# A macaron block (network, attention, network) on eight cores: three program blocks with three norm, opening and tail sequences, against one block with them rearranged

### What does this kernel compute?

```python
def ffn(x):                       # x already normalised; 3 cycles
    gf = global_net(x.mean(axis=1, keepdims=True))      # gelu, gelu, sigmoid
    out = x
    for _ in range(3):
        tf = coupling_net(out)    # 128 -> 128 -> 64 -> 32 -> 1: gelu x3, sigmoid
        coupling = 0.1 + adaptive_range * (0.7 * gf + 0.3 * tf - 0.5) * 2.0
        o_r, o_i, p_r, p_i = split(out, 4)
        out = out + coupling * concatenate([p_r, -p_i, -o_r, o_i])
    return out

def attn(x):                      # 16 heads of width 8
    Q, K, V = proj(Wq, bq), proj(Wk, bk), proj(Wv, bv)
    for cpm, iw in 16 channels:   # cpm = cos(phase_modulators)
        scores = (Q * cpm) @ (K * cpm).T * SCALE
        scores = scores * cos(KERR * scores * scores)
        acc += softmax(scores) @ V * iw
    return (acc / 16) @ Wo + bo

x = x + 0.5 * ffn(layernorm(x))   # x: (32, 256, 128)
x = x + attn(layernorm(x))
x = x + 0.5 * ffn(layernorm(x))
```

### What was edited?

Everything is one block with one PSUM tensor. The norms no longer use ScalarE: GpSimd computes variance and minus mean of a chunk and raises the variance to the power -1/2, chunk by chunk, and rows are stored at half size (factor 2 in the first Gelu). The parameters are loaded in three parts, the first two through ScalarE's queue; the cosines are a polynomial on GpSimd. In a network tanh follows its chunk two steps after layer 1 instead of three, the context network runs on pairs of chunks, the twist is four fused operations, and the half sum is on GpSimd. In the opening the scores of batches 0 and 1 come ahead of the natural scores of 2 and 3, and the first 5 exponentials run as halves, the first halves once batches 0 and 1 are kept. The tail folds the last quarter apart and adds the output by batch. The order and number of the other exponentials is as before. Input and output are laid out tile-wise by the host.

```diff
@@ class Norm @@
-    def root(self, act, first, last):
-        t = slice(first * ST, last * ST)
-        act.wait_ge(self.moments_ready, last * ST)
-        self.nc.scalar.activation(self.std[:, t], self.moments[:, t, 1], ACT.Sqrt,
-                                  bias=self.s.eps[:]).then_inc(self.std_ready, last - first)
-    def factors(self, dve, first, last):
-        t = slice(first * ST, last * ST)
-        dve.wait_ge(self.std_ready, last)
-        self.nc.vector.reciprocal(self.rstd[:, t], self.std[:, t]).then_inc(self.rstd_ready, last - first)
-        dve.wait_ge(self.rstd_ready, last)
-        self.nc.vector.scalar_tensor_tensor(out=self.shift[:, t], in0=self.moments[:, t, 0], scalar=-1.0,
-                                            in1=self.rstd[:, t], op0=ALU.mult, op1=ALU.mult
-                                            ).then_inc(self.shift_ready, last - first)
+    def roots(self, pool, k):
+        t, nc = slice(k * ST, (k + 1) * ST), self.nc
+        pool.wait_ge(self.moments_ready, (k + 1) * ST)
+        nc.gpsimd.tensor_scalar(self.variance[:, t], self.moments[:, t, 1], LN_EPS, float(self.over ** 2), ALU.add,
+                                ALU.mult).then_inc(self.root_step, 1)
+        nc.gpsimd.tensor_scalar(self.minus_mean[:, t], self.moments[:, t, 0], -1.0, 0.0, ALU.mult,
+                                ALU.add).then_inc(self.root_step, 1)
+        pool.wait_ge(self.root_step, 2 * k + 2)
+        nc.gpsimd.tensor_tensor(self.rstd[:, t], self.variance[:, t], self.s.minus_half[:], ALU.pow
+                                ).then_inc(self.rstd_ready, 1)
     def normalise(self, eng, engine, t, done):
-        eng.wait_ge(self.shift_ready, t // ST + 1)
-        engine.tensor_scalar(self.normed[:, t, :], self.s.x[:, t, :], self.rstd[:, t:t + 1], self.shift[:, t:t + 1],
-                             ALU.mult, ALU.add).then_inc(done, 1)
+        eng.wait_ge(self.rstd_ready, t // ST + 1)
+        engine.tensor_scalar(self.rows[:, t, :], self.s.x[:, t, :], self.minus_mean[:, t:t + 1], self.rstd[:, t:t + 1],
+                             ALU.add, ALU.mult).then_inc(done, 1)
...
+    def tensor(self, pe, guard=None):
+        self.turn(pe, 0)
+        for t in range(STEPS + 2):
+            if 1 <= t <= STEPS:
+                if t == 1:
+                    pe.wait_ge(self.s.ffn_loaded, 16)
+                self.layer2(pe, t - 1)
+            if t in (2, 4):
+                self.context_matmul(pe, t // 2 - 1, 1)
+            if t >= 2:
+                if t == 2:
+                    pe.wait_ge(self.s.w4_ready, 2)
+                    pe.wait_ge(self.s.ones_set, 1)
+                    if not guard:
+                        pe.wait_ge(self.norm.moments_ready, 4 * ST)
+                self.layer4(pe, t - 2)
+            if t == 4:
+                self.context_matmul(pe, 1, 2)
+            if t < STEPS:
+                self.layer1(pe, t)
+            if t in (1, 3):
+                self.context_matmul(pe, t // 2, 0)
+            if t == 2:
+                self.context_matmul(pe, 0, 2)
+            if 1 <= t <= STEPS:
+                if t == 1 and not guard:
+                    pe.wait_ge(self.norm.moments_ready, 3 * ST)
+                self.layer3(pe, t - 1)
+            if t + 1 < STEPS:
+                self.turn(pe, t + 1)
+            if t == 5 and guard:
+                pe.wait_ge(self.g_act, 6)
+                guard.sums(pe)
...
+    def scalar(self, act):
+        nc, s, p = self.nc, self.s, self.s.params
+        self.put(act, 0, True)
+        for t in range(STEPS + 2):
+            if t >= 2:
+                u = t - 2
+                act.wait_ge(self.l3_ready, u + 1)
+                nc.scalar.activation(s.h3[0:ST * STRIP, u % 2, :], s.psum[0:ST * STRIP, self.L3, 0:P], ACT.Gelu,
+                                     bias=col(p, "b3")[0:ST * STRIP, :]).then_inc(self.h3_ready, 1)
+            if 1 <= t <= STEPS:
+                u = t - 1
+                act.wait_ge(self.l2_ready, u + 1)
+                nc.scalar.activation(s.h2[:, u % 2, :], s.psum[:, self.L2, 0:P], ACT.Gelu,
+                                     bias=col(p, "b2")).then_inc(self.h2_ready, 1)
+            if t in (2, 4):
+                self.context_act(act, t // 2 - 1, 1)
+            if t >= 2:
+                u = t - 2
+                act.wait_ge(self.l4_ready, u + 1)
+                if u >= CHUNKS:
+                    act.wait_ge(self.coef_ready, u - CHUNKS + 1)
+                nc.scalar.activation(self.th[:, u % CHUNKS, :], s.psum[:, self.L4, 0:2 * ST], ACT.Tanh,
+                                     scale=0.5).then_inc(self.tanh_ready, 1)
+            if t == 4:
+                self.context_act(act, 1, 2)
+            if CHUNKS <= t < STEPS:
+                self.put(act, t, False)
+            if t < STEPS:
+                act.wait_ge(self.l1_ready, t + 1)
+                nc.scalar.activation(s.h1[:, t % 2, :], s.psum[:, self.L1 + t % 2, 0:STEP_COLS], ACT.Gelu,
+                                     bias=col(p, "b1"), scale=2.0).then_inc(self.h1_ready, 1)
+            if t in (1, 3):
+                self.context_act(act, t // 2, 0)
+            if t == 2:
+                act.wait_ge(s.consts_ready, 3)
+                self.context_act(act, 0, 2)
+            if t + 1 < CHUNKS:
+                self.put(act, t + 1, True)
...
+    def product(self, dve, u, to, add):
+        nc, rows, coef = self.nc, self.rows_of(u), self.coef[:, u % 2]
+        dve.wait_ge(self.tanh_ready, u + 1)
+        if u >= 2:
+            self.product_done(dve, u - 2)
+        nc.vector.scalar_tensor_tensor(out=coef.rearrange("p (s t) -> p s t", t=ST),
+                                       in0=self.th[:, u % CHUNKS, :].rearrange("p (s t) -> p s t", t=ST),
+                                       scalar=self.s.ffn_consts[:, 0:1],
+                                       in1=self.base[:, u % CHUNKS, :].rearrange("p (s o) -> p s o", o=1)
+                                       .to_broadcast([P, 2, ST]),
+                                       op0=ALU.mult, op1=ALU.add).then_inc(self.coef_ready, 1)
+        dve.wait_ge(self.coef_ready, u + 1)
+        for k in range(ST):
+            out, of, plus = [x[:, k, :].rearrange("p (k q) -> p k q", k=4) for x in (to, rows, add)]
+            nc.vector.scalar_tensor_tensor(out=out[:, 0::3, :], in0=of[:, 2:0:-1, :], scalar=coef[:, k:k + 1],
+                                           in1=plus[:, 0::3, :], op0=ALU.mult, op1=ALU.add)
+            ins = nc.vector.scalar_tensor_tensor(out=out[:, 1:3, :], in0=of[:, 3::-3, :],
+                                                 scalar=coef[:, ST + k:ST + k + 1],
+                                                 in1=plus[:, 1:3, :], op0=ALU.mult, op1=ALU.add)
+        return ins
...
+    def vector(self, dve, guard=None, next_norm=None):
+        dve.wait_ge(self.s.consts_ready, 3)
+        for u in range(STEPS):
+            k = u % CHUNKS
+            if u in (0, 2):
+                self.bases(dve, u // 2)
+            if u < STEPS - CHUNKS:
+                self.product(dve, u, self.rows_of(u + CHUNKS), self.rows_of(u)).then_inc(self.rows_ready, 1)
+            else:
+                dve.wait_ge(self.half_added, k + 1)
+                self.product(dve, u, self.x_of(k), self.x_of(k)).then_inc(self.x_ready, 1)
+            if u == 4 and guard:
+                guard.flag(dve)
+            if next_norm and u >= STEPS - CHUNKS:
+                dve.wait_ge(self.x_ready, k + 1)
+                next_norm.statistics(dve, k)
+                if k:
+                    next_norm.normalise_vector(dve, k - 1)
+        if next_norm:
+            next_norm.normalise_vector(dve, CHUNKS - 1)
...
+    def half_add(self, pool, k):
+        pool.wait_ge(self.rows_ready, 2 * CHUNKS + k + 1)
+        self.nc.gpsimd.tensor_tensor(self.x_of(k), self.x_of(k), self.rows_of(2 * CHUNKS + k), ALU.add
+                                     ).then_inc(self.half_added, 1)
...
+    def tensor(self, pe, guard):
+        ffn = self.ffn
+        guard.spread(pe)
+        ffn.turn(pe, STEPS)
+        ffn.turn(pe, STEPS + 1)
+        pe.wait_ge(self.s.groups_loaded, 16)
+        self.project(pe, 0)
+        ffn.turn(pe, STEPS + 2)
+        ffn.turn(pe, STEPS + 3)
+        self.values(pe, 0)
+        self.natural_scores(pe, 0)
+        self.natural_scores(pe, 1)
+        self.project(pe, 1)
+        self.values(pe, 1)
+        self.turn_maxima(pe, 0)
+        self.scores(pe, 0)
+        self.scores(pe, 1)
+        self.natural_scores(pe, 2)
+        self.natural_scores(pe, 3)
+        self.turn_maxima(pe, 1)
+        self.scores(pe, 2)
+        self.scores(pe, 3)
+        pe.wait_ge(self.st_kept, BATCH)
...
+    def scalar(self, act, table_call):
+        ffn = self.ffn
+        ffn.put(act, STEPS, False)
+        self.nc.scalar.activation(table_call, self.s.minus_half[:, 0:1], ACT.Exp)
+        ffn.put(act, STEPS + 1, False)
+        self.high_parts(act, 0)
```

(224 more changed lines are left out.)

1443 lines of the change are left out of this document (621 added, 822 removed).

### What does the profiler show before the change?

How to read it: one execution, slowest core, us unless ns; L and a number is a source line. 1 busy time by engine, 2 the same in 40 slices (tenths; PEclk the granted TensorE clock), 3 DMA queues, 4 the chain that set the end, 5 groups by cost and what they waited for, 6 DMA issues and landing times. The chain is left out here.

```text
span 540.9 us, 8406 instructions; the slowest of 8 cores (536.5 to 540.9 us)
## 1 busy us (share of the span) xinstructions
PE 413.4 (76%) x3351; PEld 163.6 (30%) x3351; DVE 479.2 (89%) x627; ACT 487.1 (90%) x402; POOL 9.9 (2%) x23
## 2 busy tenths in 40 slices
PE   6988868967677698776768976767766766768796
PEld 4554523322222223221212322222121211114453
DVE  5687399999999999999999999999999999995346
ACT  4775399999999999999999999999999999994565
POOL 3001000000000000000000000000000000000100
PEclk9999579999999999999999999999999999999989
DMA  6000000000000000000000000000000000000001
GB/s 166 2 2 0 0 2 1 1 0 2 1 0 1 1 1 1 1 2 0 1 1 1 1 1 1 2 0 1 1 0 1 2 0 1 2 1 0 2 1 39
DMA packets 2647, 3.31 MB, mean 6 GB/s; under 512 B 176, under 2 KB 2224, under 8 KB 2608
## 3 DMA queue, kind: packets, MB, share of 16 engines
q1 hardware_dynamic: 2608, 2.77, 1.9%
HBM read 2.25 MB, written 0.52 MB: 5 GB/s over the span
## 5 line engine op out<-in xcount | busy, mean ns | idle before, releaser
L1187 ACT ACTIVATE ex<-st 128x2048 f32<-128x2048 f32 x235 | 423.5, 1895 | 0.2 <-issue 0.2
L1283 PE MATMUL att_psum<-ex,v_now 128*32 128x512 f32 x2048 | 246.0, 602 | 103.0 <-ACT ex L1187 99.5
L1283 PEld LDWEIGHTS att_psum<-ex,v_now 128*32 128x32 f32 x2048 | 54.6, 109 | 249.9 <-ACT ex L1187 170.9
L1415 DVE STREAM_TRANSPOSE turned<-att_psum 128x512 f32<-128x512 f32 x64 | 44.8, 705 | 5.0 <-PE att_psum L1283 3.8
L1396 DVE SCALAR_TENSOR_TENSOR frac<-frac,bits 128x2048 f32<-128x2048 f32 x21 | 48.0, 2288 | 0.4
L1403 DVE SCALAR_TENSOR_TENSOR ex<-ex,frac 128x2048 f32<-128x2048 f32 x21 | 48.1, 2289 | 0.3
L1392 DVE SCALAR_TENSOR_TENSOR ex<-frac 128x2048 f32<-128x2048 f32 x21 | 47.5, 2261 | 0.1
L1342 DVE TENSOR_REDUCE peak<-att_psum 128x4 f32<-128x1024 f32 x28 | 33.3, 1215 | 0.0
L1356 DVE COPY st<-att_psum 128x1024 f32<-128x1024 f32 x28 | 33.2, 1217 | 0.0
L1384 DVE TENSOR_SCALAR bits<-st,chan_bits 128x2048 uint32<-128x2048 f32 x21 | 26.7, 1272 | 0.9
L1388 DVE TENSOR_SCALAR frac<-bits 128x2048 uint32<-128x2048 uint32 x21 | 25.8, 1227 | 0.7
(11 more groups left out here) (199 smaller groups left out, 404.1 us busy)
## 6 DMA issues: line engine op xcount, KB each, us to landing
groups<-in_groups_dram SPq DMA_DIRECT2D x1, 656.0 KB, 9.6
params<-in_params_dram SPq DMA_DIRECT2D x1, 633.0 KB, 6.8
x<-in_x_dram SPq DMA_DIRECT2D x4, 128.0 KB, 3.5
out_dram<-x SPq DMA_DIRECT2D x4, 128.0 KB, 1.8
early<-in_early_dram SPq DMA_DIRECT2D x1, 392.0 KB, 8.4
```

What stands on the lines that cost most here:

```text
L1187: nc.scalar.activation(ex[:, slot].rearrange("p b k q -> p (b k q)"), st[:, pair, c % HPP].rearrange("p b q -> p (b q)"), ACT.Exp, scale=s ...
L1283: ins = nc.tensor.matmul(psum[STRIP * b:STRIP * (b + 1), bank, :], v_now[:, b, kc, h * HPP + jj, :], ex[:, slots[0]:slots[1] + 1:slots[1] ...
L1415: nc.vector.transpose(turned[:, 2 * (g % 4):2 * (g % 4) + 2].rearrange("p w c s -> p (w c s)"), psum[:, PV + g % 4, :]).then_inc(pv_used, 1)
```

### How long did it take before?

| what | value |
| --- | --- |
| device time, three executions | 547.18, 547.46, 554.11 us; median 547.46 |
| span of the profiled execution, slowest core | 540.9 us (cores 536.5 to 540.9) |
| PE busy | 413.4 us, 76% |
| DVE busy | 479.2 us, 89% |
| ACT busy | 487.1 us, 90% |
| POOL busy | 9.9 us, 2% |
| granted TensorE clock in 40 slices, in tenths (9 is full) | 9999579999999999999999999999999999999989 |

### What was expected?

ScalarE's 235 exponentials were taken as an untouched 423.5 us floor, with chains of small dependent operations setting the pace around it. The sum was 547.5 - 12 (ahead) - 4.5 - 4.5 (behind) - 0.5 (joined blocks) = 526 us, range 518 to 534.

### What happened to the run time?

The edit cost 4.0% of the run time.

The kernel after takes 572.7 us (median of 4, 571.91 to 573.71) against 550.79 us for the kernel before on the same chip; the ratio is 1.040, interval 1.029 to 1.052. It is slower. One of the four executions of the kernel before, 569.03 us, was a slow one (over 1.5% above the fastest), and ratios and intervals here go by fast executions alone. Beside the experiments the kernel before was run again, and its medians over seven executions each were 552.9 and 547.8 us.

What follows compares the result with a forecast made beforehand.

Steps and rivals of the forecast that it cites:

- the rate of the networks: In both networks: a step stays bound by ScalarE's five operations, near 2.0 us, since the puts stay there.
- the shorter drain: End of the first network, 28.8 us to its last tanh: the drain is a step shorter, 2 us less.
- The last network was to be 4.5 us shorter: Last network, 35.0 us to the end: the 2.17 us wait at the cycle's turn and a drain step go.
- 3 us less for the two roots and the table load: Between the first network's last tanh and the first split parts, 5.8 us: 3 us less.
- The opening and the exponentials together: Opening's chain stays about 23 us with half of five exponentials inside it; the exponentials stay a 423.5 us floor.
- the second miss: Opening: half of five exponentials run inside its chain, 4.7 us gained, less 1 us for five more instructions.
- The first put: Start of the kernel: small first load and roots per chunk bring it from 10.37 to 7.5 us, 3 less.
- the tail to the first put of the last network: After the last exponential, 14.7 us: shorter fold and outputs by batch give 4.5 us.
- My strongest rival: Norms: GpSimd operations of 2 us, and ScalarE running ahead of VectorE, eat 24 us; ends at 550 us; no separate chance.
- the other form, the low clock: Milder rival: without the warming matmuls TensorE stays at 1.2 GHz longer, costing a few us; no separate chance.

### Why was the prediction wrong?

**The step that failed is the rate of the networks.** I forecast that a step stays near 2.0 us because ScalarE's five operations stay. Five mistakes are in it.

1. *What bounds a step.* In the kernel before TensorE is busy without a break in the cycles: its operations of a step begin 2.02 us apart in all, while ScalarE still has idle time. The five operations of ScalarE were not the bound.
2. *What stood between the put and layer 1.* Before, ScalarE copies the turned rows first and then has two Gelus, during which TensorE does layers 2 and 3 and then layer 1. After, the copy comes behind the Gelus and tanh, right ahead of the Gelu that needs layer 1. TensorE, with the rest of the step behind it, stands still 0.54 us for the copy in every step from the second cycle on, and ScalarE then waits for layer 1. The step is 2.63 us at 2.4 GHz.
3. *What the gap does to the clock.* At 1.2 GHz the same step takes 4.10 us, and both networks ran so for most of their length: 51.0 us instead of 28.8, and 47.6 instead of 35.0. I had priced a lower clock at "a few us".
4. *The warming matmuls.* I saw that they were cut and took them for small change. The first network's rate hangs on them as well as on the order.
5. *The step at full clock.* Even with the copy put first and the full clock a step takes 2.35 us and not 2.02, since TensorE then waits 0.35 us for the Gelu of layer 3 ahead of layer 4 (2.02 and 0.35 make 2.37). Before, layer 4 came a step later and did not wait. No run tried this lag alone.

**The main cause of the slowdown is that both networks run for most of their length with TensorE at 1.2 instead of 2.4 GHz (51.0 us instead of 28.8, and 47.6 instead of 35.0), and two edits bring this about, each of them enough alone.** In the kernel before, moving the copy alone to its late place gave 581.4 us, 1.061 times the time of before (interval 1.050 to 1.071); cutting the warming alone gave 572.6 us, 1.048 times (1.043 to 1.053), and slowed both networks. In the kernel after, restoring the copy's place alone gave 557.6 us; restoring the warming of the start, the turn and the opening alone left it at 571.4; restoring the copy's place and the warming of the start and the turn, with the opening and tail still as in after, gave 550.6 us, within the noise of before (ratio 1.002, interval 0.988 to 1.015). Because each suffices, undoing only this warming hardly moves the slowest core. In the new kernel the last network needs only the order: 31 us with the copy first. The first needs both, and even then five of eight cores lost the clock for a part of it or all, from the first cycle on, where the copy's place is not changed.

That the gap acts through the clock is shown by a run which changed no dependence: two idle matmuls in each gap, 40 in all, gave 558.4 us, 14 us less than the kernel after, with steps of 2.64 us at full clock in the last network. The gap does not take the clock every time: with the warming restored and the copy left late, two of eight cores went through the last network at full clock with 0.54 us idle in each step.

**What the clock does not explain.** With the copy first and the warming restored, three cores had the full clock through both networks. The longest of them had a span of 539.0 us, not 20 us under the 540.9 of before. Four terms of my sum are wrong there, by 18 us together:

- The first network was to be 2 us shorter and took 32.2 instead of 28.8, since its steps are longer. From the last layer 1 to the last tanh took 3.15 us instead of 3.8, so the shorter drain gave 0.65 us and not 2.
- The last network was to be 4.5 us shorter and took 35.4 instead of 35.0; the one core of before with the full clock through both networks did it in 32.4.
- From the last tanh to the first split part I forecast 3 us less for the two roots and the table load; it took 5.2 us instead of 5.8.
- The opening and the exponentials together took 1.6 us more, where I had counted 3.7 less; see the second miss.

The Trainium skill, "TensorE: Matmul & The Clock Gate", section "What's actually happening", says that "the default state is throttled, and activity releases the throttle". Read so, a thinner stream of matmuls can fall to the lower level, and the trace of the kernel after agrees: on one core of the first network, with 0.54 us idle in steps of 2.63, the grant fell from 1.00 to 0.50 at 38.9 us. Elsewhere it agrees less: with less warming in the kernel before, TensorE was busy 10.00 of 10.00 us and the grant stayed at 0.50. There the measurement decides: steady work did not bring the clock back before the end of that network.

**The terms that held.** The first put came at 7.4 us, 3 earlier, as forecast. GpSimd's norms did no harm: the variance, mean and power of a chunk take 0.19, 0.19 and 0.71 us and the tail to the first put of the last network shrank by 5.5 us (4.5 forecast). My strongest rival, GpSimd operations of 2 us, was therefore wrong as well, though the time ended on its side and 22 us beyond it; the other form, the low clock, was the right mechanism with a price of about a tenth of the real one (34.8 us over both networks).

**The second miss, the halved exponentials.** I gave them 4.7 us of gain and 1 us of cost. The stage from first to last exponential grew by 9.3 us:

```profile
ACT ex L1065 <- DVE st L669: 5.3, 1, 5.3
...
ACT ex L1065 <- DVE st L1251: 1.4, 1, 1.4
ACT ex L1065 <- PE psum L1187: 0.9, 1, 0.9
ACT ex L1065 <- PE psum L1179: 0.9, 2, 0.5
```

These are ScalarE's waits in the exponentials of the kernel after (total, times, longest), where the kernel before has 0.2 us. It does 4.84 us of half exponentials and then waits 5.3 us until the scores of the last two batches are kept; then it is ahead of VectorE and TensorE, which gives three further waits, 3.2 us, and 0.9 us go to the greater number of instructions. The first exponential came 5.9 us earlier after the split parts, so the halves and the early scores together cost 3.4 us where I had counted 3.7 of gain. The low clock of the networks is not the reason: with the copy first and the warming restored, the core at full clock through both networks has the same waits (5.3, 1.4, 0.9 and 0.9 us), and the stage took 432.5 to 432.8 us on all eight. How much of it is the halves' own doing was not tried.

What stays open: why the clock falls in the first cycle of the new kernel on some cores even with 18 warming matmuls, and why, once low, it comes back early on one core and late on the next in the same program. With the copy first, the first network took 36.7 us on one core and 44.9 on another of the same execution. Open too is why the last network keeps the clock in the new kernel with 8 and 14 warming matmuls ahead of it, and lost it on seven cores in the old one with the same numbers.

### What carries over to other kernels?

Before pricing a reordered software pipeline, follow one step round the ring of engines and ask what each has to do between giving a result and needing the next; a copy that feeds the busiest engine belongs at the front of the step. Read which engine has no idle time in the steady step, not which has the most operations. Where the granted clock stands at its full level over a stretch with little slack, price the loss of that clock for the whole stretch as a risk of every new gap and every removed warming matmul, and restore suspects together as well as one by one.

### What did the runs show of the hardware that was not expected?

- Small gaps can be enough: after one or two steps of 2.63 us with 0.54 us idle the grant fell from 1.00 to 0.50 on four cores in the first network of the kernel after, and with 0.73 us idle in 2.82 it fell on all eight in that of the kernel before with the late copy. They are not always: with more warming two of eight cores kept 1.00 through the last network of the new kernel with its gaps.
- A 3.69 us wait ahead of the network, after 9 warming matmuls in the kernel before, left it at 0.50 for the network's 44.9 us.
- A stream without gaps does not always bring the clock back: 3.49 us steps with TensorE busy 10.00 of 10.00 us stayed at 0.50 to the end of the network.
- At half clock a layer 1 pair of matmuls takes 1.22 us instead of 0.70, and a step with a gap 4.10 instead of 2.63.
- GpSimd's power of -1/2 on 128 x 2 values took 0.7 us, its other operations of that size 0.19 us.
